# Gate-times-up product of the experts on GpSimd, last block norm's small operations on GpSimd, new places of the stream pieces

### What is the reference?

```python
for each of the 8 sequences x [256, 128], ctx [1601, 96]:
    x = norm(x + self_attention_rope(x))            # 16 heads of 8, causal
    x = norm(x + cross_attention_1head(x, ctx))     # scores 256 x 1601
    # experts: 32 experts of 64, top 8 within 4 of 8 groups, and one shared pair
    s = sigmoid(x @ gate_w.T)
    combine = top8(s + bias, grouped) -> s / s.sum() * 2.5
    g, u = silu(x @ w_gate.T), x @ w_up.T           # for every expert
    x = norm(x + ((g * u * combine) @ w_down.T) + shared(x))
    x = norm(x + self_attention_relative(x))        # 16 heads, causal, relative positions
    x = norm(x + cross_attention_12heads(x, ctx, mask))  # scores 12 x 256 x 1601
    x = norm(x + two_column_ffn(x))
# norm(v) = (v - mean) * (var + 1e-5) ** -0.5
```

### What was edited?

The product `ga * ub` of each chunk is taken from VectorE and issued on GpSimd. VectorE signals with a new semaphore `me_gb` that `ga` and `ub` are written and the bank was read; gate and up of chunk c wait for that, `down` still waits for `h2` (`me_h`). VectorE no longer waits for its own result before the product, and waits for `h2` of chunk c - 2 before it writes `ga` again. For the norm after the stream (n = 5), the two small operations (variance plus epsilon, minus mean) go to GpSimd as tensor-tensor operations against constant tiles. All rows of AHEAD are new, with the same number of pieces; the totals of stream pieces before each front piece differ. Three of them are shown.

```diff
-            {0: [0, 1, 0, 0, 0, 0, 0, 0, 0, 0, 0, 0, 0, 0, 0, 0, 1, 0, 0, 0, 0, 0, 0, 1, 1, 0, 1, 0, 0, 0, 0, 4, 0],
+            {0: [0, 0, 0, 0, 0, 0, 0, 0, 0, 0, 0, 0, 1, 1, 0, 0, 0, 0, 1, 0, 0, 0, 0, 0, 1, 0, 0, 0, 0, 2, 1, 1, 0],
...
-             2: [0, 3, 0, 0, 0, 3, 1, 3, 2, 1, 1, 2, 2, 0, 3, 0, 1, 0, 2, 0, 1, 2, 0, 2, 1, 0, 2, 0, 3, 2, 3, 2, 1, 2, 1],
+             2: [3, 2, 0, 1, 1, 1, 3, 2, 2, 1, 0, 2, 2, 2, 0, 2, 1, 1, 1, 0, 2, 1, 2, 0, 2, 1, 2, 0, 3, 1, 0, 2, 0, 3, 0],
...
-            {5: [65, 6, 5, 11, 38, 0, 1, 0, 3, 33]},
+            {5: [68, 1, 10, 1, 61, 1, 0, 4, 11, 2]},
@@ TensorE, experts
                 def up(c):
                     if c >= 2:
-                        pe.wait_ge(me_h.sem, me_h.at(b, c - 1))
+                        pe.wait_ge(me_gb.sem, me_gb.at(b, c - 1))
@@ GpSimd, rounds
                 pool.wait_ge(nv[n].sem, nv[n].at(b, 1))
+                if n == 5:
+                    g.tensor_tensor(side.nm[:], side.mv[:, :, 0], minus[:], ALU.mult)
+                    then(g.tensor_tensor(var, side.mv[:, :, 1], small[:], ALU.add))
                 then(g.tensor_tensor(y, var, fixed[:], ALU.pow))
                 then(g.tensor_tensor(q, side.nm[:], y, ALU.mult))
@@ GpSimd, in place of idle pieces
+            def experts(b):
+                for _ in range(2 + 1 + ROUTING - 1):
+                    yield
+                for c in range(EC + 1):
+                    pool.wait_ge(me_gb.sem, me_gb.at(b, c + 1))
+                    nc.gpsimd.tensor_tensor(h2[:, c % 2, :], ga[:, c % 2, :], ub[:, c % 2, :], ALU.mult).then_inc(me_h.sem, 1)
+                    yield
+                    if c == 0:
+                        for _ in range(EC // 4):
+                            yield
+                yield
+                yield from rounds(b, 3, front)
@@ VectorE, normalise
-                step(m)
-                settle()
-                ts(side.nr[:, 0, :], side.mv[:, :, 1], EPS, None, ALU.add)
-                ts(side.nm[:], side.mv[:, :, 0], -1.0, None, ALU.mult).then_inc(nv[n].sem, 1)
+                if n == 5:
+                    m.then_inc(nv[5].sem, 1)
+                else:
+                    step(m)
+                    settle()
+                    ts(side.nr[:, 0, :], side.mv[:, :, 1], EPS, None, ALU.add)
+                    ts(side.nm[:], side.mv[:, :, 0], -1.0, None, ALU.mult).then_inc(nv[n].sem, 1)
@@ VectorE, experts
                     dve.wait_ge(me_tn.sem, me_tn.at(b, c + 1))
+                    if c >= 2:
+                        dve.wait_ge(me_h.sem, me_h.at(b, c - 1))
                     stt(ga[:, c % 2, :], tnh[:, c % 2, :], 1.0, bank(6 + c % 2, P, 0, SEQ), ALU.add, ALU.mult)
                     u = bank(6 + c % 2, P, SEQ, SEQ)
                     if c == 0:
-                        step(ts(ub[:, 0, :], u, 0.5 / UP ** 2, None, ALU.mult))
+                        m = ts(ub[:, 0, :], u, 0.5 / UP ** 2, None, ALU.mult)
                     else:
                         if c == 1:
                             dve.wait_ge(me_cc.sem, me_cc.at(b, EC // 2))
-                        step(tt(ub[:, c % 2, :], u, spread((c - 1) // 2)[:, (c - 1) % 2 * SEQ:((c - 1) % 2 + 1) * SEQ], ALU.mult))
-                    settle()
-                    tt(h2[:, c % 2, :], ga[:, c % 2, :], ub[:, c % 2, :], ALU.mult).then_inc(me_h.sem, 1)
+                        m = tt(ub[:, c % 2, :], u, spread((c - 1) // 2)[:, (c - 1) % 2 * SEQ:((c - 1) % 2 + 1) * SEQ], ALU.mult)
+                    m.then_inc(me_gb.sem, 1)
                     yield
```

More of the change, by code:

```diff
@@ L123 @@
 PART_BANK = [0, 4, 0, 4, 0, 4]
-STEPS = (61, 68, 170, 26, 17)
+STEPS = (44, 51, 134, 25, 16)
 SLOT = 32
@@ L293, in decoder_kernel @@
         fixed = sb("fixed", [P, QT])
+        small = sb("small", [P, QT])
+        minus = sb("minus", [P, QT])
         qk_h = sb("qk_h", [P, 2, SEQ], F16)
@@ L402, in decoder_kernel @@
         nv = [count(f"nv{n}") for n in range(7)]
-        nw = [count(f"nw{n}", 2) for n in range(7)]
+        nw = [count(f"nw{n}", 3 if n == 5 else 2) for n in range(7)]
         def both(name, per):
@@ L480, in decoder_kernel @@
         me_cc = count("me_cc", EC // 2)
+        me_gb = count("me_gb", EC + 1)
         me_h = count("me_h", EC + 1)
@@ L1205, in normalise @@
                     act.wait_ge(x_out.sem, b.n * 16 + 16)
-                act.wait_ge(nw[n].sem, nw[n].at(b, 2))
+                act.wait_ge(nw[n].sem, nw[n].at(b, nw[n].per))
                 y = side.nri[:].bitcast(F32)
@@ L1469, in then @@
                     done += 1
-                    if done < 2:
+                    if done < nw[n].per:
                         pool.wait_ge(nw[n].sem, nw[n].at(b, done))
@@ L1549, in cross_steps @@
                     yield
-            run(pool, lambda n, b: [lambda: attention_low(b, 0), lambda: context_attention(b), lambda: chain(idle(PIECES[2] - NORM), rounds(b, 3, front)), lambda: attention_low(b, 1),
+            run(pool, lambda n, b: [lambda: attention_low(b, 0), lambda: context_attention(b), lambda: experts(b), lambda: attention_low(b, 1),
                                  lambda: cross_steps(b, 0, CUT), lambda: chain(idle(PIECES[5] - NORM), rounds(b, 6, front)), lambda: cross_steps(b, CUT, XH), lambda: idle(PIECES[7]),
@@ L1574, in _ @@
             v.memset(fixed[:], -0.5)
+            v.memset(small[:], EPS)
+            v.memset(minus[:], -1.0)
             dve.wait_ge(dve_self, 11)
```

### Where does the old version spend its time?

One profiled execution on the slowest core, in us unless ns is written; L12 is line 12 of the kernel. 1 busy time (PEld: TensorE's weight loads), 2 busy tenths in 40 slices (PEclk: granted clock), 3 DMA queues, 4 the chain that ended last, 5 costly groups with the idle time before them and its releaser, 6 DMA issues.

```text
span 1868.7 us, 46700 instructions
## 1 busy us (share of the span) xinstructions
PE 1697.8 (91%) x19768; PEld 1341.1 (72%) x19768; DVE 1158.1 (62%) x3067; ACT 912.7 (49%) x1891; POOL 1003.0 (54%) x1088
## 2 busy tenths in 40 slices
PE   5787789899999999999999999999999998999996
PEld 2544477677786777777876877877777777868885
DVE  6355447755676657755676656756677556765653
ACT  2622354456454554456444565445544554545553
POOL 2502363368535684367735584366734686356664
PEclk6675799999999999999999999999999999999998
DMA  6100010000000010000100010000100000000000
GB/s 181 48 1 1 1 30 2 1 2 20 15 2 2 2 31 4 2 2 5 31 1 2 2 31 4 2 2 2 31 4 2 2 2 5 1 2 2 2 5 4
DMA packets 24101, 22.88 MB, mean 12 GB/s; under 512 B 16267, under 2 KB 22133, under 8 KB 23413
## 3 DMA queue, kind: packets, MB, share of 16 engines
q1 hardware_dynamic: 23892, 19.89, 3.9%
HBM read 18.83 MB, written 1.05 MB: 11 GB/s over the span
## 4 chain that ended last, share of the span: by engine, by line
PE 72%; DVE 15%; ACT 8%; POOL 3%; issue 2%; ACTq 0%; POOLq 0%; DVEq 0%
PE ps L941 6%; PE ps L943 6%; PE ps L908 6%; PE ps L942 6%; PE ps L959 5%; PE ps L960 5%; PE ps L961 5%; PE ps L1118 3%; DVE xmax_x L1818 3%; PE ps L981 2%; DVE smax L1740 2%; POOL pr_l L1456 2%; PE ps L782 2%; PE ps L775 1%; PE ps L745 1%
## 5 line engine op out<-in xcount | busy, mean ns | idle before, releaser
L1456 POOL TENSOR_TENSOR xp_l<-xp 128x512 f16<-128x512 f32 (+1 forms) x672 | 657.2, 982 | 612.7 <-ACT xp L1301 612.2
L1301 ACT ACTIVATE xp<-ps 128x512 f32<-128x512 f32 (+1 forms) x672 | 380.3, 566 | 494.5 <-PE ps L943 382.1
L1818 DVE TENSOR_REDUCE xmax_x<-ps 128x1 f32<-128x512 f32 x576 | 387.3, 685 | 179.5 <-PE ps L908 176.1
L1456 POOL TENSOR_TENSOR pr_l<-pr 128x512 f16<-128x512 f32 (+1 forms) x248 | 249.8, 1035 | 114.8 <-ACT pr L1253 114.0
L959 PE MATMUL ps<-c_tok,xp 128*128 128x97 f16 (+1 forms) x1248 | 193.2, 209 | 0.0
L961 PE MATMUL ps<-c_tok,xp_l 128*128 128x97 f16 (+1 forms) x1248 | 192.5, 208 | 0.0
L960 PE MATMUL ps<-c_tok,xp 128*128 128x97 f16 (+1 forms) x1248 | 192.4, 208 | 0.0
L959 PE MATMUL ps<-cx_tok,xp 128*128 128x97 f16 (+1 forms) x1248 | 191.7, 208 | 0.6 <-POOL xp_l L1456 0.6
L961 PE MATMUL ps<-cx_tok,xp_l 128*128 128x97 f16 (+1 forms) x1248 | 191.0, 207 | 0.0
L960 PE MATMUL ps<-cx_tok,xp 128*128 128x97 f16 (+1 forms) x1248 | 190.9, 207 | 0.0
L943 PE MATMUL ps<-xq_h,c_hl 96*128 96x256 f16 (+1 forms) x624 | 172.8, 277 | 0.0
(11 more groups left out here) (361 smaller groups left out, 4360.9 us busy)
## 6 DMA issues: line engine op xcount, KB each, us to landing
ct<-in_ctxT SPq DMA_DIRECT2D x8, 600.4 KB
raw_tok<-in_ctx SPq DMA_DIRECT2D x8, 576.0 KB
c_wg<-in_wg SPq DMA_DIRECT2D x1, 1088.0 KB, 7.4
c_wu<-in_wu SPq DMA_DIRECT2D x1, 1088.0 KB, 9.7
c_wd<-in_wd SPq DMA_DIRECT2D x1, 1088.0 KB, 4.9
xin<-in_x SPq DMA_DIRECT2D x8, 128.0 KB, 2.1
out<-ys SPq DMA_DIRECT2D x8, 128.0 KB, 1.9
c_wd<-in_sel SPq DMA_DIRECT2D x1, 768.0 KB
```

Of the source, the lines that this page charges most:

```text
L1301: fn(xp_slot(i, n)[0:k_, 0:w], bank(first_bank + n % 2, k_, 0, w), ACT.Exp, scale=scale).then_inc(xa_e[i].sem, 1)
L1456: sub = lambda out, a, b_: nc.gpsimd.tensor_tensor(out, a, b_, ALU.subtract)
L1818: red(cross.xmax[:, t, c:c + 1], bank(PART_BANK[q], P, 0, PARTS[c][1]), AX.X, ALU.max).then_inc(xa_xd[1].sem, 1)
```

### How fast was the old version?

| | |
|---|---|
| median of three runs | 1867.55 us (1866.2 to 1868.79) |
| profiled execution | 1870.49 us, span 1868.7 us |
| TensorE busy | 1697.8 us (91%) |
| VectorE busy | 1158.1 us (62%), 3067 instructions |
| GpSimd busy | 1003.0 us (54%), 1088 instructions |
| ScalarE busy | 912.7 us (49%) |
| TensorE granted clock, mean | 0.947 |
| first 187 us: TensorE busy, granted clock | 136.32 us, 0.67 |
| 561 to 748 us: TensorE busy, granted clock | 174.86 us, 0.99 |

### What was expected?

The prediction took TensorE, busy 91% of the span, to bound the kernel. A gain of 9 us less 2 us, about 7 us, gave 1860 us, 80% range 1845 to 1875 us.

### Faster or slower?

The edit cost 0.92% of the run time.

The changed kernel takes 1884.12 us in the median of 19 runs (1877.1 to 1902.49), the kernel before 1868.79 us in 19 runs on the same chips (1866.2 to 1884.15). The ratio is 1.0092 with a 95% interval from 1.0067 to 1.0116.

What follows compares the result with a forecast made beforehand.

Steps and rivals of the forecast that it cites:

- a gain of 9 us from a less loaded VectorE: Over the whole kernel: fewer TensorE waits for row maxima on VectorE, a gain of 5 to 13 us, summed as 9 us.
- an eighth to a quarter of TensorE's waits for row maxima would go: Waits before the stream's matmuls (26.2 us) and weight loads (37.5 us): this share lies in experts' stretches or goes, gaining 5 to 13 us.
- VectorE's 58 us: 136 products of 0.426 us taken off VectorE, 58 us of its 1158 us, most of them not on the path.
- 26 us of each 210 us: The experts' stretches, claimed as the only place where row maxima queue behind the experts' work on VectorE.
- the small operations of the norm after the stream: 16 small operations leaving VectorE, about 0.16 us each; off the path except in the last sequence, costing under 0.5 us there.
- the exposed product in the first sequence: First sequence's experts, without stream pieces to fill the gap: slower GpSimd product delays h2, eight rounds cost 2 to 3 us.
- a few microseconds either way for the new order: New places of the stream pieces: a few microseconds of gain or loss around the sum of about 7 us gain.
- The strongest way to the other side: Later sequences: product behind a 1.04 us subtraction delays down 0.2 us in half of 119 chunks, about 1881 us; no own chance.

### Why was the prediction wrong?

**The forecast.** I expected 1860 us in a range from 1845 to 1875 us, faster with a chance of 0.58: a gain of 9 us from a less loaded VectorE, less 2 us for the exposed products of the first sequence. The kernel took 1884.12 us against 1868.79 us (ratio 1.0092, interval 1.0067 to 1.0116). It was slower.

**The main cause.** Neither half of the change made the kernel faster, and each costs most of the loss by itself. With only the work moved to GpSimd and every place as before the kernel took 1881.51 us against 1868.96 us beside it (ratio 1.0067); in its trace TensorE's waits for the product, now the slower one of GpSimd, grew from 5.5 to 12.8 us. With only the new places of the stream pieces it took 1884.69 us against the same 1868.96 us (ratio 1.0079), from 1871.7 us at a mean granted clock of TensorE of 0.947 to 1887.9 us at 0.939. Both together gave 1.0092, less than the sum of the two.

**The step that failed: an eighth to a quarter of TensorE's waits for row maxima would go.** Those waits were 26.2 us ahead of matmuls and became 24.4 us; ahead of weight loads 37.5 us became 35.6 us. With the new places and the product still on VectorE they were 24.4 and 35.5 us, so under these places the move of the product took nothing off them. One period of the loop took 214.8 us before and 215.1 us after, though VectorE was busy 11 us less in it. The waits for maxima do not lie where the product was. In one sequence's stretch of product chunks in the loop of the kernel before (728 to 765 us) TensorE shows no wait at all, since stream pieces lie between the chunks. The slack can be seen on the other engines there, in the waits of the changed kernel (750.8 to 774.8 us; total us, times, longest us):

```profile
ACT qk L1427 <- PE ps L1108: 10.1, 12, 1.8
DVE gu L2059 <- ACT qk L1427: 9.4, 13, 1.5
POOL h L1550 <- DVE gu L2066: 8.5, 11, 1.5
...
PEld ps L1121 <- POOL h L1550: 0.5, 1, 0.5
```

VectorE, ScalarE and GpSimd wait for TensorE's chain, and hardly anything waits for them. VectorE's 58 us were slack; I had put a part of the waits into the experts' stretch without asking in which windows they stood. I had also taken that stretch as 26 us of each 210 us; from the first product to the last it is 36 us of 215 us (726.9 to 762.9 us).

One reading was wrong the other way. I had taken the small operations of the norm after the stream as about 0.16 us each, but the eight that add epsilon to the variance took 2.38 us in the mean in the kernel before, most of them 3.0 us:

```profile
L1678 DVE TENSOR_SCALAR nr_x<-mv_x 128x2 f32<-128x2 f32 x8 | 19.0, 2376 | 0.3
```

So VectorE was relieved of 81 us and not of some 60, and still TensorE gained nothing by it.

**The step that held: the exposed product in the first sequence, 2 to 3 us.** GpSimd takes 0.725 us for it, VectorE 0.426 us. VectorE's chunks of the first sequence in the changed kernel:

```profile
112.78 0.42 DVE L2059 SCALAR_TENSOR_TENSOR gu<-qk,ps 128x256 f32<-128x256 f32 x1 [1.03 <-ACT qk L1427]
...
116.20 0.42 DVE L2059 SCALAR_TENSOR_TENSOR gu<-qk,ps 128x256 f32<-128x256 f32 x1 [1.04 <-ACT qk L1427]
```

Two chunks take 3.42 us in place of 3.08 us; eight such rounds are 2.7 us. The experts of the first sequence grew from 48.2 to 51.8 us; with those 17 products back on VectorE they took 49.2 us, so 2.6 us of the growth are the product and 1.0 us the new places.

**The second step that failed: a few microseconds either way for the new order.** The new places alone cost 15.7 us. The sum had no term for the granted clock of TensorE, which changed with the places of the stream pieces. In the second self-attention VectorE works nearly without a pause and TensorE has few matmuls. In the changed kernel's profile that hole in the loop is as deep as in the kernel before. The window of 4 us with the fewest matmuls has 18 of them and 2.30 us of busy TensorE in both, and 8 us hold 53 matmuls in the changed kernel and 52 in the kernel before:

```profile
810.50:814.50 4.00, 2.30 (x18) 1.14 (x15) 3.54 (x10) 1.63 (x4) 1.23 (x2) 1.00 0.00 0
806.90:814.90 8.00, 4.80 (x53) 2.98 (x50) 6.96 (x20) 2.80 (x7) 3.71 (x5) 1.00 0.00 0
```

(The columns are start and end, length, busy us of PE, PEld, DVE, ACT and POOL, granted clock, DMA share, GB/s.) After such a hole the clock can fall from 1.00 to 0.50, to 1.2 GHz, for one short stretch or for 17 us while the stream fills TensorE again. The depth of the hole alone does not decide it. In the kernel before, at 801 us, and in these rows the clock stays at 1.00. With only the new places, behind a hole of 18 matmuls and 2.31 us, it was 0.64 from 804 to 808 us. With the loop of the changed kernel and only the first sequence's 17 products back on VectorE, it stood at 0.50 for four windows of 4 us from 1032 us on, and at 0.57 for one at 816 us. Three measurements show what the places do:

- The kernel before with nothing changed but the places around the second self-attention took 1903.43 us (ratio 1.0196) at mean clocks of 0.915 to 0.922 where the kernel before has 0.946 to 0.949 in most of its executions. Its period grew from 214.8 to 221.8 us with about 17 us at the lower clock, about 100 us into each of four periods. In this kernel the hole is deeper, with 34 matmuls in 8 us where there were 52.
- The kernel before with all the new places took 1884.69 us (ratio 1.0079): 1871.7 us at a clock of 0.947, and 1884.7 to 1887.9 us at 0.936 to 0.941. So the new places alone can give the whole measured loss, and scatter with it.
- In the changed kernel's profile the second self-attention of the second sequence took 63.3 us at 0.89 in place of 55.8 us at 0.97, and 57.1 us at 0.97 with those places put back.

By 63.3 us times 0.11 less 55.8 us times 0.03, the clock is 5.3 of the 7.5 us that this stage lost; in the rest are longer waits, 2.5 us for shift rows on VectorE where it had been 1.2 us and 2.1 us for low halves on GpSimd where there had been none. The Trainium skill, page "TensorE: Matmul & The Clock Gate", section "HAM oscillation — how this bites in real kernels", states that waits for transfers between groups of matmuls throttle the array again, so that the next group starts cold. The trace agrees that the fall comes behind a thin stretch, but here TensorE waited for VectorE and ScalarE, and in the kernel that took 1903.43 us matmuls were in flight for 1.57 us of the 4 us from 807.1 us on, before the clock fell. The same page states, in the section "What's actually happening", that the point of transition varies from run to run of one kernel. Two profiled executions of the changed kernel agree with it: the second sequence up to the norm of its experts took 153.8 us at 0.91 in one and 156.7 us at 0.89 in the other.

**The product's own cost beyond the first sequence.** With every place as before and only the work on GpSimd the kernel took 1881.51 us (ratio 1.0067), in all four executions within 2.5 us of each other. I had priced that at 2 us. Its profiled execution is 8.7 us longer in span at the same mean clock as before (0.947). Some 2.5 us are the exposed products; a period of the loop is 1.1 us longer, the first one 2.1 us. TensorE's waits for the product grew from 5.5 to 12.8 us over the span, and in the loop from none to three of 0.2 us in a period, 0.7 us in all. So about half of the 1.1 us is idle time of TensorE (12.91 to 13.47 us in a period), in which these waits stand. The other half is longer busy time (201.89 to 202.43 us). In this period the short low-clock stretch stands about 105 us into it (0.57 from 811 to 815 us) and not 22 us (0.73 from 720 to 724 us in the kernel before); that this makes the other half was not isolated. With the exposed products back on VectorE as well the time was 1880.62 us: the experts were 2.5 us shorter, but the stage of the second sequence's first self-attention was 6 us longer at a clock of 0.62 in place of 0.73, and the 1.1 us per period stayed.

**The strongest way to the other side** was a product on GpSimd that stands behind a low-half subtraction and delays the down matmul in half of the later chunks, 1881 us. The time is near that by luck, for the mechanism is found only in small. With the new places TensorE waited for the product 8.4 us in all ahead of matmuls against 5.5 us before, 4.5 us of it in the first sequence, and one chunk of 17 waited 0.2 us in a period of the loop; with the old places three did. I had put half of the chunks at 0.2 us. Nor was the wait that of a product that stood behind a subtraction: in all three GpSimd had been idle for 0.63 to 0.84 us when VectorE's factors came, and the product's own 0.73 us follows.

**What stays open.** Why the new places bring more falls of the clock to the changed kernel, when its hole is no deeper, is not known. The median execution, 1884.12 us, is one of five at a mean clock of 0.960, and none of these was profiled. The kernel before took 1870 us at 0.963, so this loss of 14 us is not told by the mean clock, and which stages hold it is not known. The changed kernel's executions at 1892 to 1902 us were not profiled either. That long low-clock stretches in the loop make them is inferred from their mean clock and from the profile of the kernel with the first 17 products on VectorE, which has two of them and took 1897.07 us at 0.931. With the places around the second self-attention put back in the changed kernel the time was 1882.45 us (ratio 1.0062, interval 1.0043 to 1.0081) and not clearly less than the 1883.04 us (1.0072, 1.0045 to 1.0099) of the changed kernel beside it. So with the product on GpSimd those places are not the whole of the loss. The norm's two operations were moved with the product in every kernel that has it on GpSimd and were not tried alone, so a part of what is called the product's cost can be theirs.

### What carries over to other kernels?

Before a relieved engine is given a price, look at the windows in which the work is taken away: here TensorE waited for nothing there, and 81 us less work on VectorE gained nothing, whatever the waits for it summed to over the span. Where TensorE is at its limit in most stretches and thin in a few, the order of the pieces can decide its clock (1903.43 us against 1870.2 us by two entries of a table): look at the granted clock of each stretch before and after, and at the matmuls in the thinnest few microseconds, with the window moved in small steps, as one fixed window showed 30 matmuls where the next showed 18. The depth of such a hole is a warning and no forecast: behind equal holes the clock stayed, fell briefly, or fell for 17 us. Whether work put there would keep it up was not tried. A saving in the start of such a kernel can be taken back by the next stretch at the lower clock, so several executions with their clocks, and a profile, have to be read together.

### What was not expected of the hardware?

- A stretch of about 8 us with TensorE at 2.3 to 2.5 of 4 us busy (a window moved along it finds 15 to 18 matmuls in the thinnest 4 us) was followed in one period by a short fall of the clock (one window of 4 us at 0.57) and in the next by 17 us at half the clock, in the same execution and with the same instructions (the kernel with the first 17 products on VectorE, at 816 and 1032 us).
- In many periods the fall was short, with windows of 4 us at 0.57 to 0.77; in the long ones the clock stayed at 0.50 for 12 to 16 us although TensorE was busy all the time.
- Executions at a mean clock of 0.960 took 1884 us, longer than those at 0.948, which took 1878 us; in the kernel before, 0.963 went with 1870 us and 0.949 with 1868 us. A higher mean clock is therefore not by itself a quicker execution.
- In the kernel before, an operation of VectorE on 128x2 numbers took 3.0 us in six of eight places (the first at 464.4 us), and 0.17 us at the least. Beside the one at 679.4 us GpSimd worked without a pause, from 678.1 to 682.4 us. With the new places and this operation still on VectorE the mean was 0.84 us in place of 2.38 us.
